# A two-layer decoder block: diagonal bands gathered by ScalarE, solves and joins of different sequences alternated, second projections moved ahead

**Trace summary.** The page is one execution under the profiler, slowest core; times in us unless marked ns, Lnnn a source line. Parts: engine busy times, 40 slices in busy tenths (PEclk is TensorE's granted clock), DMA queues, the critical chain, the costliest instruction groups (busy, mean ns, idle before and its releaser), DMA issues.

```text
span 392.5 us, 7192 instructions; the slowest of 8 cores (384.6 to 392.5 us)
## 1 busy us (share of the span) xinstructions
PE 325.1 (83%) x2829; PEld 248.4 (63%) x2829; DVE 286.6 (73%) x702; ACT 166.2 (42%) x357; POOL 115.7 (29%) x108
## 2 busy tenths in 40 slices
PE   3973897999999999961477039999999999999994
PEld 3343664998988844330134039996757996789994
DVE  4864896876856759489999999689390369964385
ACT  2565753475534226830543033131445535673330
POOL 2000054637851610995015000044010264004210
PEclk9985998899999999995679655555999999999999
DMA  6553574200000000000100000000000000000000
GB/s 167 157 127 109 175 152 152 77 2 3 3 1 2 0 0 3 0 0 0 39 1 3 0 2 2 2 0 2 0 3 4 2 2 0 2 2 2 2 1 28
DMA packets 11117, 12.00 MB, mean 31 GB/s; under 512 B 3350, under 2 KB 8774, under 8 KB 11084
## 3 DMA queue, kind: packets, MB, share of 16 engines
q1 hardware_dynamic: 10364, 11.22, 10.7%
q10 hardware_dynamic: 720, 0.33, 0.3%
HBM read 11.27 MB, written 0.27 MB: 29 GB/s over the span
## 4 chain that ended last, share of the span: by engine, by line
PE 37%; DVE 15%; ACT 1%; issue 1%; POOL 0%; DVEq 0%; ACTq 0%
PE ps L966 5%; PE ps L872 4%; PE ps L1539 4%; PE ps L1548 4%; DVE all_lanes L1112 3%; PE ps L949 3%; PE ps L941 3%; PE ps L958 2%; PE ps L983 2%; DVE delta_qk L1271 2%; DVE delta_prod L1308 2%; DVE delta_nb L1342 2%; DVE delta_x L1293 2%; DVE delta_x L1318 2%; PE ps L931 2%; PE ps L1412 1%
## 5 line engine op out<-in xcount | busy, mean ns | idle before, releaser
L200 POOL TENSOR_TENSOR rstd<-spread,minus_half 128x1 f32<-128x1 f32 x24 | 13.3, 559 | 107.4 <-DVE spread L193 107.4
L1087 POOL TENSOR_TENSOR delta_norm<-delta_norm,minus_half 128x8 f32<-128x8 f32 x8 | 13.6, 1697 | 87.3 <-DVE delta_norm L1139 87.3
L872 PE MATMUL ps<-delta_wv,delta_xT 128*128 128x512 f32 x64 | 30.3, 623 | 0.0
L1112 DVE TENSOR_TENSOR all_lanes<-ps,all_lanes 128x512 f32<-128x512 f32 x32 | 20.1, 683 | 6.6 <-POOL all_lanes L1080 6.5
L1080 POOL TENSOR_TENSOR all_lanes<-all_lanes,delta_beta 128x1024 f32<-128x1024 f32 x8 | 15.0, 1896 | 26.9 <-ACT all_lanes L1022 26.9
L1308 DVE TENSOR_TENSOR delta_prod<-delta_x 128x30 f32<-128x30 f32 (+14 forms) x60 | 21.3, 354 | 1.7
L872 PEld LDWEIGHTS ps<-delta_wv,delta_xT 128*128 128x128 f32 x64 | 12.6, 201 | 15.0 <-issue 15.0
L1318 DVE TENSOR_TENSOR delta_x<-delta_x,delta_prod 128x30 f32<-128x30 f32 (+14 forms) x60 | 20.5, 342 | 1.6
L1072 POOL TENSOR_TENSOR all_lanes<-delta_upto,delta_gl 128x512 f32<-128x512 f32 x16 | 16.0, 1040 | 15.4 <-DVE delta_beta L1193 15.4
L966 PE MATMUL ps<-all_lanes 128*128 128x64 f32 x128 | 20.5, 331 | 0.0
L1238 PE MATMUL ps<-delta_xT,delta_wqk 128*128 128x512 f32 x16 | 10.3, 781 | 11.6 <-DVE all_lanes L1112 11.6
(11 more groups left out here) (286 smaller groups left out, 878.0 us busy)
## 6 DMA issues: line engine op xcount, KB each, us to landing
delta_wv<-in_L_attn_conv SPq DMA_DIRECT2D x4, 512.0 KB, 5.1
quant_n<-in_L_ffn_expert_w SPq DMA_DIRECT2D x1, 1024.0 KB, 7.1
early_context_wkv<-in_L_xattn_Wkv SPq DMA_DIRECT2D x1, 512.0 KB, 3.8
routed_w<-in_L_ffn_w1T SPq DMA_DIRECT2D x1, 512.0 KB, 4.0
routed_w<-in_L_ffn_w3T SPq DMA_DIRECT2D x1, 512.0 KB, 3.7
routed_w<-in_L_ffn_w2T SPq DMA_DIRECT2D x1, 512.0 KB, 4.5
early_delta_raw<-in_L_attn_WqkvT SPq DMA_DIRECT2D x2, 256.0 KB, 3.2
delta_wz<-in_L_attn_WzT SPq DMA_DIRECT2D x1, 512.0 KB, 3.7
```

The lines of the kernel that those rows point to most:

```text
L872: mm = nc.tensor.matmul(bank(T, b, 0), D_.xT[:, b, k:k + 128], D_.wv[:, k, 512 * h:512 * h + 512], start=(k == 0), stop=(k == 3))
L1112: mm = nc.vector.tensor_tensor(by_key_head(out[h][:, b, :, :])[:, :, r, :, :], product, by_key_head(D_.gd[h][:, b, :, :])[:, :, r, :, :], ...
```

**Timings so far.**

- time, median of 3 runs: 392.19 us (391.21 to 394.37)
- time of the profiled execution: 394.31 us
- span of its slowest core: 392.5 us (cores 384.6 to 392.5)
- busy in the span: TensorE: 325.1 us, 83%
- VectorE: 286.6 us, 73%
- ScalarE: 166.2 us, 42%
- GpSimd: 115.7 us, 29%
- chain that ended last: TensorE, VectorE: 37%, 15%

**Computes.**

```python
def _forward(hidden_states, W_qkv, conv_w, W_z, W_b, W_a, dt_bias, A_log, norm_weight, W_out):   # L1_attn
    mixed = hidden_states @ W_qkv.T
    y = conv_general_dilated(mixed.transpose(0, 2, 1), conv_w, (1,), [(3, 0)], ..., feature_group_count=CONV_DIM)
    mixed = silu(y).transpose(0, 2, 1)
    z = (hidden_states @ W_z.T).reshape(b, s, 16, 64)
    beta = sigmoid(hidden_states @ W_b.T)
    g = -exp(A_log) * softplus(hidden_states @ W_a.T + dt_bias)
    q, k, v = split(mixed, [KEY_DIM, 2 * KEY_DIM], axis=-1)      # q, k: 8 heads, repeated to 16
    q = q * 64 ** -0.5
    def step(Sst, inp):
        q_t, k_t, v_t, g_t, b_t = inp
        Sst = Sst * exp(g_t)[..., None, None]
        kv = einsum('bhkv,bhk->bhv', Sst, k_t)
        delta = (v_t - kv) * b_t[..., None]
        Sst = Sst + k_t[..., None] * delta[..., None, :]
        return Sst, einsum('bhkv,bhk->bhv', Sst, q_t)
    _, o = scan(step, S0, xs)
    h_ = o.transpose(1, 0, 2, 3) * silu(z)
    h_ = h_ * rsqrt(mean(h_ * h_, axis=-1, keepdims=True) + 1e-6) * norm_weight
    return h_.reshape(b, s, VAL_DIM) @ W_out.T

x = x + _L0_attn_ref(_layernorm(x), ...)      # window of 64 keys
x = x + _L0_xattn_ref(_layernorm(x), ctx_1024, ...)
x = x + _L0_ffn_ref(_layernorm(x), ...)       # top 2 of 8 experts
x = x + _L1_attn_ref(_layernorm(x), ...)      # the delta rule above
x = x + _L1_xattn_ref(ctx_1024, ctx_1024, _layernorm(x), ...)
x = x + _L1_ffn_ref(_layernorm(x), ...)       # ternary weights, top 1 of 8 experts
```

**Modification.**

`gather` (new, ScalarE) copies the four diagonal bands of `n` into one compact buffer, so that `spread` is one transpose of 128 partitions in the place of four of 32 partitions. On the way back `placed` is one transpose into a second compact buffer `xr`, from which `second` reads, and `lay` (new, ScalarE) copies it into `nb`. `zeros` is one memset of 128 partitions. The value and gate projections of half 1 (`v_ps.1`, `z_ps.1`) run ahead of `first.0` and have buffers of their own. TensorE's instructions of `first`/`second`, and of `solve0`/`carry`/`solve1`, alternate head by head where the merge puts different kinds of different sequences side by side. The order of a few weight loads at the start is changed, and all `MERGE` strings are new. Left out of the diff below are the strings, the same `yield` edits of `carry` and `solve1`, and the renames of `D_.v`, `D_.z` to `D_.v[h]`, `D_.z[h]`.

```diff
--- before.py
+++ after.py
@@ -42,11 +42,11 @@
         "vector": "xn top sub sh sum rsum score best place sel0 sel x3.0 x3.1 prod.0 prod.1 y.0 y.1 y.2 z x_new stats.0 stats.1 stats.2",
         "gpsimd": "power xs.0 xs.1 rstd"},
     "delta": {
-        "tensor": "xT_ps ba_ps v_ps.0 z_ps.0 gram.0 keys.0 gram.1 keys.1 "
-                  "first.0 second.0 solve0.0 carry.0 solve1.0 output.0 turn_h.0 out.0 v_ps.1 z_ps.1 "
+        "tensor": "xT_ps ba_ps v_ps.0 z_ps.0 gram.0 keys.0 gram.1 keys.1 v_ps.1 z_ps.1 "
+                  "first.0 second.0 solve0.0 carry.0 solve1.0 output.0 turn_h.0 out.0 "
                   "first.1 second.1 solve0.1 carry.1 solve1.1 output.1 turn_h.1 out.1",
-        "scalar": "xT ba silu_v.0 silu_z.0 decay.0 decay.1 keep_q.0 join.0 keep_u0.0 keep_u1.0 square.0 keep_hT.0 "
-                  "silu_v.1 silu_z.1 keep_q.1 join.1 keep_u0.1 keep_u1.1 square.1 keep_hT.1",
+        "scalar": "xT ba silu_v.0 silu_z.0 decay.0 gather.0 decay.1 gather.1 silu_v.1 silu_z.1 keep_q.0 lay.0 join.0 keep_u0.0 keep_u1.0 square.0 keep_hT.0 "
+                  "keep_q.1 lay.1 join.1 keep_u0.1 keep_u1.1 square.1 keep_hT.1",
         "vector": "xn n.0 p.0 n.1 p.1 sub.0 gate.0 squares.0 mean.0 add_x.0 sub.1 gate.1 squares.1 mean.1 add_x.1 stats.0 stats.1 stats.2",
         "gpsimd": "rows.0 beta.0 rows.1 beta.1 root.0 scale_h.0 root.1 scale_h.1 rstd"},
     "biased": {
@@ -82,22 +82,22 @@
 MERGE = {
...
 }
@@ -810,11 +810,14 @@
     D_.raw = [T.early(f"delta_raw{k}", [128, 512]) for k in range(2)]
     late = T.mem.within(T.late_region, "delta_")
     D_.nb, D_.xc, D_.qh = late("nb", [128, B * 8, 64]), late("xc", [128, B * 8, 32]), late("qh", [128, B * 8, 32])
+    D_.bands, D_.xr = keep("delta_bands", [128, B * 8, 32]), keep("delta_xr", [128, B * 8, 32])
     D_.x, D_.prod = late("x", [128, 32, 32]), late("prod", [128, 240])
 
     D_.n = [T.all_lanes(1024 * h, [8, 128]) for h in HALVES]
     D_.gd = [T.all_lanes(2048 + 1024 * h, [8, 128]) for h in HALVES]
-    D_.v, D_.y, D_.z = (T.all_lanes(4096 + 512 * k, [8, 64]) for k in range(3))
+    vz = T.mem.within(T.qk_region, "delta_")
+    D_.v, D_.z = [T.all_lanes(4096, [8, 64]), vz("v1", [128, B, 8, 64])], [T.all_lanes(5120, [8, 64]), vz("z1", [128, B, 8, 64])]
+    D_.y = T.all_lanes(4608, [8, 64])
     D_.norm = [keep(f"delta_norm{h}", [128, B, 8]) for h in HALVES]
     conv = A["L1_attn_conv"]
     D_.small_in = T.mem.load("delta_small_in", [
@@ -867,16 +870,19 @@
                     pe.wait_ge(*quant.done("vector", "borders"))
                     pe.wait_ge(*st.done("scalar", "ba", b))
                 else:
-                    pe.wait_ge(*st.done("scalar", "keep_hT.0", b))
+                    pe.wait_ge(*st.done("vector", "p.1", b))
                 for k in range(4):
-                    mm = nc.tensor.matmul(bank(T, b, 0), D_.xT[:, b, k:k + 128], D_.wv[:, k, 512 * h:512 * h + 512], start=(k == 0), stop=(k == 3))
+                    mm = nc.tensor.matmul(bank(T, b, h), D_.xT[:, b, k:k + 128], D_.wv[:, k, 512 * h:512 * h + 512], start=(k == 0), stop=(k == 3))
                 mm.then_inc(st.tensor[b], 1)
             return step
 
         def z_ps(h):
             def step(b):
                 pe.wait_ge(*D_.wz_in)
-                pe.wait_ge(*st.done("scalar", f"silu_v.{h}", b))
+                if h == 0:
+                    pe.wait_ge(*st.done("scalar", "silu_v.0", b))
+                else:
+                    pe.wait_ge(*st.done("vector", "p.1", b))
                 nc.tensor.matmul(bank(T, b, 0), D_.xT[:, b, 3:131], D_.wz[:, 512 * h:512 * h + 512], start=True, stop=True).then_inc(st.tensor[b], 1)
             return step
@@ -907,16 +913,17 @@
 
         def first(h):
             def step(b):
-                pe.wait_ge(*st.done("vector", f"p.1", b))
-                if h:
-                    pe.wait_ge(*st.done("scalar", "silu_z.1", b))
+                pe.wait_ge(*st.done("vector", "p.1", b))
+                pe.wait_ge(*st.done("scalar", "keep_hT.0" if h else "silu_z.1", b))
                 pe.wait_ge(*inverse.done("vector", f"turned.{h}"))
                 for i in range(8):
                     for g in range(2):
                         rows, down = slice(64 * g, 64 * g + 32), slice(64 * g + 32, 64 * g + 64)
                         mm = nc.tensor.matmul(T.ps[b][down, 32 * i:32 * i + 32], D_.n[h][rows, b, i, down], D_.xc[rows, 8 * b + i, :],
                                               start=True, stop=True)
-                mm.then_inc(st.tensor[b], 1)
+                    if i == 7:
+                        mm.then_inc(st.tensor[b], 1)
+                    yield
             return step
 
         def second(h):
@@ -925,21 +932,28 @@
                 pe.wait_ge(*st.done("scalar", f"keep_q.{h}", b))
                 if h:
                     pe.wait_ge(*st.done("vector", "add_x.0", b))
+                else:
+                    pe.wait_ge(*st.done("scalar", "silu_v.1", b))
                 for i in range(8):
                     for g in range(2):
                         rows, down = slice(64 * g, 64 * g + 32), slice(64 * g + 32, 64 * g + 64)
-                        mm = nc.tensor.matmul(T.ps[b][rows, 512 + 32 * i:544 + 32 * i], D_.qh[down, 8 * b + i, :], D_.nb[down, 8 * b + i, 32:64],
+                        mm = nc.tensor.matmul(T.ps[b][rows, 512 + 32 * i:544 + 32 * i], D_.qh[down, 8 * b + i, :], D_.xr[down, 8 * b + i, :],
                                               start=True, stop=True)
-                mm.then_inc(st.tensor[b], 1)
+                    if i == 7:
+                        mm.then_inc(st.tensor[b], 1)
+                    yield
             return step
 
         def solve0(h):
             def step(b):
                 pe.wait_ge(*st.done("scalar", f"silu_v.{h}", b))
                 pe.wait_ge(*st.done("scalar", f"join.{h}", b))
+                pe.wait_ge(*inverse.done("vector", "zeros"))
                 for i in range(8):
-                    mm = nc.tensor.matmul(T.ps[b][0:64, 64 * i:64 * i + 64], D_.nb[0:64, 8 * b + i, :], D_.v[0:64, b, i, :], start=True, stop=True)
-                mm.then_inc(st.tensor[b], 1)
+                    mm = nc.tensor.matmul(T.ps[b][0:64, 64 * i:64 * i + 64], D_.nb[0:64, 8 * b + i, :], D_.v[h][0:64, b, i, :], start=True, stop=True)
+                    if i == 7:
+                        mm.then_inc(st.tensor[b], 1)
+                    yield
             return step
 
         def carry(h):
...
@@ -1006,14 +1024,17 @@
                 if h == 0:
                     for other in range(B):
                         act.wait_ge(*before.done("tensor", "z_ps", other))
+                else:
+                    for other in range(B):
+                        act.wait_ge(*st.done("tensor", "keys.1", other))
                 act.wait_ge(*st.done("tensor", f"v_ps.{h}", b))
-                nc.scalar.activation(D_.v[:, b, :, :], bank(T, b, 0), ACT.Silu).then_inc(st.scalar[b], 1)
+                nc.scalar.activation(D_.v[h][:, b, :, :], bank(T, b, h), ACT.Silu).then_inc(st.scalar[b], 1)
             return step
 
         def silu_z(h):
             def step(b):
                 act.wait_ge(*st.done("tensor", f"z_ps.{h}", b))
-                nc.scalar.activation(D_.z[:, b, :, :], bank(T, b, 0), ACT.Silu).then_inc(st.scalar[b], 1)
+                nc.scalar.activation(D_.z[h][:, b, :, :], bank(T, b, 0), ACT.Silu).then_inc(st.scalar[b], 1)
             return step
 
         def decay(h):
@@ -1030,6 +1051,28 @@
                 mm.then_inc(st.scalar[b], 1)
             return step
 
+        def gather(h):
+            def step(b):
+                act.wait_ge(*st.done("vector", f"n.{h}", b))
+                if h:
+                    act.wait_ge(*inverse.done("vector", "spread.0"))
+                for q in range(4):
+                    rows = slice(32 * q, 32 * q + 32)
+                    mm = nc.scalar.activation(head(D_.bands, b)[rows, :, :], D_.n[h][rows, b, :, rows], ACT.Copy)
+                mm.then_inc(st.scalar[b], 1)
+            return step
+
+        def lay(h):
+            def step(b):
+                act.wait_ge(*inverse.done("vector", f"placed.{h}"))
+                if h:
+                    act.wait_ge(*st.done("tensor", "solve1.0", b))
+                for q in range(4):
+                    rows, at = slice(32 * q, 32 * q + 32), 32 * (q % 2)
+                    mm = nc.scalar.activation(head(D_.nb, b)[rows, :, at:at + 32], head(D_.xr, b)[rows, :, :], ACT.Copy)
+                mm.then_inc(st.scalar[b], 1)
+            return step
+
         def join(h):
             def step(b):
                 act.wait_ge(*st.done("tensor", f"second.{h}", b))
...
@@ -1286,12 +1330,10 @@
         def spread(h):
             def step():
                 for b in range(B):
-                    dve.wait_ge(*delta.done("vector", f"n.{h}", b))
+                    dve.wait_ge(*delta.done("scalar", f"gather.{h}", b))
                 if h:
```

(80 more changed lines are left out.)

8 lines of the change are left out of this document (4 added, 4 removed).

**Outcome.** Run time went down by 6.0%.

The kernel after takes 369.08 us (median of 4 runs, 366.17 to 370.73) against 391.88 us before: ratio 0.940, 95% interval 0.933 to 0.947, about 23 us less. The profiled execution took 367.73 us.

The account below looks back on a forecast made before the run. VectorE was taken to bound the kernel before half 0's solves, full TensorE after; 10 us earlier start, 11.4 us transposes and up to 9.4 us waiting gave 21 to 31 us, taken as 26: 366 us, range 354 to 382.

Parts of the forecast that it names:

- VectorE sets the pace until the solves, and its wide turning steps bring them 10 us sooner: About 176 to 235 us: VectorE bounds; single 128-partition transposes replacing four of 32 start half 0's solves about 10 us sooner.
- The inverse of half 1 ends 21 to 31 us sooner: Half 1's inverse on VectorE: 10 us from the earlier start, 11.4 from its own transposes, up to 9.4 from waiting.
- up to 9.4 us of VectorE's wait: During half 1's inverse, VectorE waited 9.4 us for full TensorE; moving half 1's projections away removes up to that.
- From there TensorE is full to the end, and the gain stays: After half 1's inverse: TensorE stays full to the end, so the gain, taken as 26 us, reaches the kernel's time.
- a new merge only as a danger: Order of the engines' work: new waits in it, together with a clock kept at 0.50, would give 398 us.
- a mechanism for a slower kernel: Both halves' solves: small matmuls may keep the clock at 0.50, costing some 25 us; slower by over 1% had chance 0.06.
- ScalarE's cost: Sixteen band copies per direction and half, 0.376 us each, 6 us a side; gather shows perhaps 1.5 us, lay about 2.
- Alternation gives a few us or nothing: TensorE's matmuls alternating on array tiles: a gain of a few us or nothing.

**Why the time was forecast right, and what its reason left out.**

The main cause of the measured 23 us: VectorE ends its inverse of half 1 27 to 32 us sooner, because its turning steps are short and because TensorE, with work put between the small joins and solves, runs the solves of half 0 at a granted clock of 1.00 and so no longer keeps VectorE waiting. In core 5 the time from the turning back of half 0 (the end of VectorE's last transposes of its inverted bands) to that of half 1 fell from 59.3 to 37.7 us: VectorE had 13.2 us less to do in it, and its idle time went from 11.9 to 3.5 us.

The parts act so only in the new order of the work. With the bands on ScalarE and the early projections put into the order of before, the kernel took 410.5 to 411.7 us; in the new order, with alternation and another order of loads, it takes 369.1 us. That is 42 us, of which the alternation accounts for some 5 to 6 (373.8 us without it). The load order is not tried by itself; the first key products of the delta stage start at 167.9 us before and 166.7 after in core 5, and at 160.5 and 161.3 in core 0, so all that lies ahead of them gives little. What is left by this subtraction is the new merge.

The traces show where the time goes. In the old order with both parts the time between the two turnings back is 63.0 us (VectorE idle for 27.1 of them) against 37.7, and from the second of them to the last addition to x it is 62 us against 40 (core 4 of that run, core 5 of the kernel after). TensorE is busy for 58.0 of these 62 us by the profile, so the second loss is mostly its lower clock and not its waits: over 200 to 345 us the granted clock is 0.81 before, 0.64 to 0.66 with both parts in the old order, and 0.88 to 0.98 after.

That the merge helps by its interleaving is argued from the timelines, and was not tried by itself. In the new order projections of half 1 stand between the joins and solves of other sequences, so that TensorE has work while ScalarE lays and joins the next one: in core 5 it is 9.3 to 10 of 10 us busy from 220 to 250 us at a granted clock of 1.00, where the kernel before had 0.50 in every core. A better placement of the moved steps in the old order was not looked for.

Point by point:

- "VectorE sets the pace until the solves, and its wide turning steps bring them 10 us sooner": right. In one and the same core the bands of half 0 were ready 9.6 us sooner (6 to 12 over all cores), the first solve started 9.4 us sooner (229.5 us against 238.9), and a wide step took 1.94 us against four of 1.9. With the four wide steps made narrow again and all else as after, the kernel took 393.9 to 397.6 us.
- "The inverse of half 1 ends 21 to 31 us sooner": right, 31 us in that core and 27 to 32 in all, at the upper edge. But part of that sum, up to 9.4 us of VectorE's wait, was to go because the projections leave TensorE's full stretch, and the runs show that the clock is enough for it. With the projections put back behind the first output projections and all else as after, TensorE ran half 0's solves at 0.50 and VectorE was idle for 10.3 of 44.5 us; with unused matmuls in their early place besides, the granted clock was 0.88 on average and the idle time 4.1 of 38.2 us. In that pair the projections stay late, and most of the wait goes with the clock.
- "From there TensorE is full to the end, and the gain stays": this step failed in part. In core 5 the additions to x end 28.5 us sooner, the core 28.9 us. But the kernel's time is that of the slowest core. In this run that was core 0, in which the clock fell again in the solves of half 1 (0.50 from 280 to 290 us): its inverse ended 28 us sooner and its last addition only 18 us. It took 365.9 us, where core 6, at 1.00 from 240 to 300 us, took 359.3.
- What the forecast left out is the order. It priced the parts by their own rows and named a new merge only as a danger. Alone in the old order the band part made the kernel 4.1% slower and the early projections 4.7%. The forecast had a mechanism for a slower kernel: once the large projections are moved, small matmuls keep the clock at 0.50 through both halves. With both parts in the old order it did just that (0.50 from 240 to 340 us), and VectorE's waits came on top. With the bands alone the projections were still there and the clock was 1.00 from 270 to 290 us, and yet it fell to 0.57 and 0.50 in half 1's solves, behind waits of 1.39 us for ScalarE; so the projections' place is not the only way into it.
- The clock in half 0's solves was left out on the other side too. With the projections late and the early place filled with unused matmuls, the kernel took 394.7 us against 404.7 without the fill: 10 us for more work, by the clock. The same fill in the kernel before gained nothing (392.1 us), as VectorE's narrow steps opened another gap behind it and the clock fell to 0.63 and 0.50.
- So the forecast of 366 us against the measured 369.1 owes something to luck: a gain by the clock in half 0 and a loss by the clock in half 1 of the slowest core were both missing from its sum, and they partly cancel.
- ScalarE's cost was sized right for one copy (0.414 us against 0.376 assumed). VectorE waited 1.3 us (core 5) to 2.2 us (core 0) for the gather in half 1, and TensorE 0.6 us for the first `lay` and `join`, where about 2 us were forecast. At half 1's start ScalarE is nearly full in the slowest core:

```profile
260.00:270.00 10.00, 9.08 (x273) 8.05 (x273) 1.46 (x4) 9.62 (x25) 2.31 (x2) 1.00 0.02 5
```

  ScalarE is busy 9.62 of 10 us there, and VectorE 1.46. But TensorE is busy 9.08 us, so no run shows that ScalarE sets the pace.
- "Alternation gives a few us or nothing": right, 5 to 6 us, with intervals that just touch. The Trainium skill, TensorEngine Tiling (Array Packing), Key Properties, says that different tiles can load weights and multiply in parallel; the trace agrees, with two steps of 64 x 64 tiles in 1.15 us together against 1.9 us one behind the other.

On the clock, the Trainium skill, TensorE: Matmul & The Clock Gate, What's actually happening, puts it so: "the default state is throttled, and activity releases the throttle." The rows agree in that the clock fell where TensorE had gaps; but with TensorE 10.00 of 10 us busy in solves and output products it stayed at 0.50, and in the kernel before it rose where the 128x512 projections ran (0.85 from 270 to 280 us). What it would take to hold the clock at 1.00 in the old order stays open: a fill of 20 us of unused matmuls ahead of half 1's solves changed the time of the kernel with both parts by less than 2 us (412.2 us) and did not keep their clock up.

**What to carry to other kernels.**

Where engines run a fixed order, the worth of a part is not in its rows alone: a shorter step or moved work opens or closes gaps elsewhere, and the same two parts were +18 us in one order and, with the tiles alternated, -23 us in another. In a fixed order an engine that becomes faster can simply wait at the next step that needs another engine, as VectorE did for 12.2 us. Put large matmuls between small ones that wait for another engine, not all of them ahead, and look at the granted clock by stretch before and after: a stretch that enters at 1.00 with no gap may be worth as much as the work removed. When work goes to an idle engine, ask where its queue stands between two steps of the busy one.

**What the runs showed of the hardware.**

- With both parts in the old order the clock fell in a stretch in which TensorE was 6.49 of 10 us busy, in bursts on tiles of 32 and 64, and stayed at 0.50 from 240 to 340 us, where TensorE was 8 to 10 of 10 us busy in most stretches; in the kernel before the same solves of half 1 ran at 1.00 behind large projections. With the bands alone in the old order they began at 1.00 behind them and fell to 0.50, after waits of 1.39 us.
- Twenty microseconds of added 128x512 matmuls cost practically nothing where they lifted the clock of the stretch around them from 0.50 to 1.00 (412.2 us against 410.5 to 411.7 without them).
- VectorE's 32 x 32 turning of a 128-partition buffer takes 1.94 us, and of 32 partitions 1.90: here the other partitions cost next to nothing.
- Sixteen output products on full tiles (128x64, f32) took 3.7 us at a granted clock of 0.50 and 2.0 us at 1.00, and sixteen solves on 64 x 64 tiles 2.0 and 1.1 us.
